# Reordering the attention tile of an RWKV-6 and ternary feed-forward kernel: norms last in each chunk, bonus product behind the first mask, projections over four banks

## The diff under test

On VectorE, `norm1` and `norm2` of the chunk before now come after the chunk's four mix operations and its weight work. `times_b(m)`, the bonus product of the next tile, moves from the end of `part_b` to right behind the first mask, and the second mask moves ahead of the first output add. On TensorE, the four w units and the four r units go through banks 2, 3, 0, 1 instead of 0, 1, 0, 1, and their waits follow: the first two w units wait for both masks of the tile before (banks 2 and 3 hold its scores), the other two for the first two output adds.

```diff
+U_BANK = [2, 3, 0, 1]
...
     w_evac, r_evac (ScalarE):
-                              bank(u % 2), AF.Exp, scale=-1.0).then_inc(s_re, 1)
+                              bank(U_BANK[u]), AF.Exp, scale=-1.0).then_inc(s_re, 1)
...
     part_a (VectorE):
                     state(n, c + 1)
-                    if c >= 1:
-                        norm1(n, c - 1)
                     kind, a = "kkvv"[c], 4 * (c % 2)
                     if m < NT:
-                        mix(kind, m, a, a + 2)
-                    if c >= 1:
-                        norm2(n, c - 1)
-                    if m < NT:
-                        mix(kind, m, a + 2, a + 4)
+                        mix(kind, m, a, a + 4)
                     if n == Q0 and c == 0:
                         w_scales()
                     if c >= 1:
                         q_chunk(n)
+                        norm1(n, c - 1)
+                        norm2(n, c - 1)
...
     part_b (VectorE):
                     mask(m, 0)
+                    times_b(m)
                     if n < 0:
                         mask(m, 1)
...
                 if n >= 0:
+                    if m < NT:
+                        mask(m, 1)
                     for u in range(4):
                         o_add(n, u)
-                        if u == 1 and m < NT:
-                            mask(m, 1)
                         if m + 1 < NT:
                             mix("r", m + 1, 2 * u, 2 * u + 2)
                         if u < 3:
                             q_chunk(n)
                 elif m + 1 < NT:
                     mix("r", m + 1, 0, 8)
-                if m < NT:
-                    times_b(m)
...
     w_unit (TensorE):
-                if u >= 2:
-                    t.wait_ge(s_w, 4 * m + u - 1)
-                elif m >= 2:
-                    t.wait_ge(v_x1, 4 * (m - 2) + u + 1)
-                elif m == 1:
-                    t.wait_ge(s_v, u + 3)
+                if u < 2 and m >= 1:
+                    t.wait_ge(v_mask, 2 * m)
+                if u >= 2 and m >= 2:
+                    t.wait_ge(v_x1, 4 * (m - 2) + u - 1)
+                elif u >= 2 and m == 1:
+                    t.wait_ge(s_v, u + 1)
...
-                    i = t.matmul(bank(u % 2), a[:, kc, g * 128:(g + 1) * 128],
+                    i = t.matmul(bank(U_BANK[u]), a[:, kc, g * 128:(g + 1) * 128],
...
     r_unit (TensorE):
-                if u < 2:
-                    t.wait_ge(s_w, 4 * m + u + 3)
-                else:
-                    t.wait_ge(s_re, 4 * m + u - 1)
+                t.wait_ge(s_w, 4 * m + u + 1)
...
     args (TensorE):
-                elif m >= 1:
-                    t.wait_ge(v_mask, 2 * m)
+                else:
+                    t.wait_ge(s_re, 4 * m + 2)
```

More of the change, by code:

```diff
@@ L406, in w_evac @@
                     sc.wait_ge(p_args, 8 * m)
-                sc.activation(lp[:, g, hf * 512:(hf + 1) * 512], bank(u % 2), AF.Exp, scale=-1.0
+                sc.activation(lp[:, g, hf * 512:(hf + 1) * 512], bank(U_BANK[u]), AF.Exp, scale=-1.0
                               ).then_inc(s_w, 1)
@@ L995, in r_unit @@
                     for kc in range(8):
-                        i = t.matmul(bank(u % 2)[:, h * 256:(h + 1) * 256],
+                        i = t.matmul(bank(U_BANK[u])[:, h * 256:(h + 1) * 256],
                                      W["r"][:, kc, rc * 128:(rc + 1) * 128], a[:, kc, :],
```

## The program it belongs to

```python
# x: (16, 2048, 1024); 16 heads of 64
h = layernorm(x)
# xr, xk, xv, xw: tm * h + (1 - tm) * (h one token earlier)
r = sigmoid(xr @ W_r.T)
k = xk @ W_k.T
v = xv @ W_v.T
w = -softplus(-(xw @ W_w.T)) - 0.0001
# per head and token, s is a 64 x 64 state:
#   o = r @ (s + exp(u + k)[:, None] * v[None, :])     the second term is the bonus
#   s = exp(w)[:, None] * s + k[:, None] * v[None, :]
o = ((o - mean(o)) * rsqrt(var(o) + 1e-5) * ln_w + ln_b) * r
x = x + o @ W_o.T
h = layernorm(x)
# act_quant: 8-bit rounding by row; weight_quant: rounding to -1, 0, 1 times a scale of the tensor
g = silu(act_quant(h) @ weight_quant(w_gate).T) * (act_quant(h) @ weight_quant(w_up).T)
x = x + act_quant(g) @ weight_quant(w_down).T
```

## Where the time went without the edit

| what | before |
|---|---|
| time, median of 3 runs | 2543.52 us (2540.58 to 2547.21) |
| time of the profiled execution | 2540.75 us |
| its span on the slowest core | 2539.2 us |
| TensorE (PE) busy over the span | 2217.0 us (87%) |
| VectorE (DVE) busy over the span | 1531.8 us (60%) |
| ScalarE (ACT) busy over the span | 958.3 us (38%) |
| PE / DVE / ACT busy in 120 to 560 us (mostly the tiles with sums) | 377.19 / 330.63 / 261.37 of 440 us |
| PE / DVE / ACT busy in 560 to 1120 us (mostly the tiles with quantizing) | 434.00 / 428.34 / 345.67 of 560 us |
| PE / DVE / ACT busy in 1300 to 2539 us (feed-forward) | 1225.76 / 620.76 / 278.02 of 1239 us |

### Its profile

How to read it: one execution, slowest core, us unless ns; L and a number is a source line. 1 busy time by engine, 2 the same in 40 slices (tenths; PEclk the granted TensorE clock), 3 DMA queues, 4 the chain that set the end, 5 groups by cost and what they waited for, 6 DMA issues and landing times.

```text
span 2539.2 us, 43288 instructions; the slowest of 8 cores (2527.1 to 2539.2 us)
## 1 busy us (share of the span) xinstructions
PE 2217.0 (87%) x15746; PEld 1173.1 (46%) x15746; DVE 1531.8 (60%) x2740; ACT 958.3 (38%) x1534; POOL 167.8 (7%) x304
## 2 busy tenths in 40 slices
PE   3587888888877777865999999999999999999998
PEld 1355555555544444543444444444444444444443
DVE  4577777776777777864554545454545454555552
ACT  3255555556665556662221212121222222121210
POOL 1011111101111111220000000000000000000000
PEclk9699998989888888886999999999999999999999
DMA  9966676664666665566122221212131212121221
GB/s 191 161 167 163 185 181 183 187 168 117 176 168 166 173 180 166 175 180 215 33 59 61 54 71 44 71 42 71 42 71 42 71 42 71 42 71 44 69 53 47
DMA packets 300769, 284.07 MB, mean 112 GB/s; under 512 B 240912, under 2 KB 245264, under 8 KB 300560
## 3 DMA queue, kind: packets, MB, share of 16 engines
q1 hardware_dynamic: 262992, 155.46, 25.0%
q0 software_dynamic: 37568, 125.85, 18.7%
HBM read 184.79 MB, written 46.14 MB: 91 GB/s over the span
## 4 chain that ended last, share of the span: by engine, by line
PE 62%; DVE 12%; DMA 8%; issue 7%; ACT 5%; DVEq 2%; SPq 2%; ACTq 2%; POOL 0%; POOLq 0%
PE ps L1235 28%; PE ps L1246 17%; PE ps L978 4%; PE ps L996 4%; DVE mix L665 3%; DMA x<-x 2%; SPq L265 2%; PE ps L1037 1%; PE ps L1147 1%; ACTq L468 1%; DVE bst L632 1%; PE ps L1150 1%; DVE stg L590 1%; DMA stg<-wgt 1%; PE ps L1065 1%
## 5 line engine op out<-in xcount | busy, mean ns | idle before, releaser
L551 ACT ACTIVATE sil<-ps,dqg 128x512 f32<-128x512 f32 x256 | 173.9, 686 | 887.3 <-PE ps L1235 885.1
L1235 PE MATMUL ps<-wg_s,hqT 128*128 128x512 fp8e4 x2048 | 483.9, 379 | 4.9 <-DVE xres L772 2.2
L1235 PE MATMUL ps<-wu_s,hqT 128*128 128x512 fp8e4 x2048 | 483.9, 379 | 0.0
L1246 PE MATMUL ps<-wd_s,gqT 128*128 128x512 fp8e4 x2048 | 448.6, 380 | 7.0 <-DMA gqT<-gqb 7.0
L911 DVE SCALAR_TENSOR_TENSOR gu<-ps,dqu,sil 128x512 f32<-128x512 f32 x256 | 191.9, 750 | 308.3 <-PE ps L1235 227.3
L1246 PEld LDWEIGHTS ps<-wd_s,gqT 128*128 128x128 bf16 x2048 | 200.4, 98 | 250.1 <-issue 9.3
L1235 PEld LDWEIGHTS ps<-wg_s,hqT 128*128 128x128 bf16 x2048 | 199.1, 98 | 250.6 <-issue 12.8
L1235 PEld LDWEIGHTS ps<-wu_s,hqT 128*128 128x128 bf16 x2048 | 200.0, 98 | 241.9
L978 PE MATMUL ps<-Ww,mix 128*128 128x512 bf16 x512 | 162.1, 475 | 80.6 <-DVE xres L772 47.2
L665 DVE SCALAR_TENSOR_TENSOR mix<-dx,cf_s,xT 128x256 bf16<-128x256 bf16 x512 | 217.6, 479 | 2.8 <-PE ps L978 0.5
L914 DVE TENSOR_REDUCE gmx<-gu 128x1 f32<-128x512 f32 x256 | 175.6, 686 | 24.7 <-issue 1.8
(11 more groups left out here) (109 smaller groups left out, 2793.0 us busy)
## 6 DMA issues: line engine op xcount, KB each, us to landing
stg<-wgt POOLq DMA_DIRECT2D x64, 512.0 KB, 6.0
stg<-wut POOLq DMA_DIRECT2D x64, 512.0 KB, 5.8
stg<-wdt POOLq DMA_DIRECT2D x64, 512.0 KB, 5.0
xin<-x SPq DMA_DIRECT2D x32, 512.0 KB, 6.1
xres<-x SPq DMA_DIRECT2D x32, 512.0 KB, 7.2
x<-xres SPq DMA_DIRECT2D x32, 512.0 KB, 3.9
x<-x SPq DMA_DIRECT2D x32, 512.0 KB, 5.1
out<-x SPq DMA_DIRECT2D x32, 512.0 KB, 3.2
```

The lines of the kernel that those rows point to most:

```text
L551: sc.activation(sil[fc % 2][:], bank(fc % 2), AF.Silu, scale=dqg[:, g % 2:g % 2 + 1]).then_inc(s_sil, 1)
L1235: i = t.matmul(bank(b), hqT[g % 2][:, kc, :], w[:, kc, fc * 512:(fc + 1) * 512], start=(kc == 0), stop=(kc == 7))
L1246: i = t.matmul(bank(4 + hf), gqT[:, kc, :], wd[:, kc, hf * 512:(hf + 1) * 512], start=(kc == 0), stop=(kc == 31))
```

## Measured

Change in run time: -1.6%.

The kernel became faster: the ratio to the time before is 0.9835 with a 95% interval of 0.9807 to 0.9864, or about 42 us of 2543.78 (0.0165 x 2543.78), which puts the time at about 2502 us. The median over all runs, 2524.78 us, holds disturbed ones that lie higher; the undisturbed runs took 2496.36, 2503.95 and 2505.49 us. The profiled execution took 2496.36 us, with core spans from 2468.6 to 2494.8 us. The trace of before comes from core 6; core 6 is read here too, with a span of 2471.5 against 2539.2 us. That is one of the shortest spans after the change, and 15.0 us of the difference lie ahead of its first tile (its first copy of the bonus factors, `bS`, starts at 90.2 instead of 105.2 us; over all profiled executions that start scatters from 86.7 to 107.4 us), so core 6 shows the mechanism and not the size of the gain.

The account below looks back on a forecast made before the run. VectorE was taken to set the attention loop's tile boundary. Per boundary 5.6 us won less 1.6 us taken back left about 4 us, at 15 boundaries 60 us, so 2484 us was predicted, range 2460 to 2512 us.

Parts of the forecast that it names:

- 15 boundaries between tiles at 4 us: Attention loop: about 4 us saved at each of 15 tile boundaries, 60 us in all.
- 5.6 us per boundary leave the path: TensorE at the tile boundary: first output chunk (2.45 us) and second w unit (3.15 us) no longer lie on the path.
- The 1.6 us taken back for a slow restart: TensorE still pauses before the next state and restarts slowly (w unit 3.15 to 3.57 us against 1.90): 1.6 us lost per boundary.
- the norms' place would bring nothing: Norms behind the mixes fill VectorE's waits for rstd, which TensorE's units outlast: counted as nothing.
- The strongest way to the other side: TensorE sets the boundary; later first w unit paid 15 times, about 50 us, giving 2595 us; slower by over 0.3%: 0.05.
- the feed-forward stage did not change: Feed-forward stage: claimed to stay unchanged.

## Afterwards

### Why the prediction was mostly right, and 60 us became 42

The change was forecast at 60 us faster (2484 us, range 2460 to 2512). The ratio of 0.9835 (0.9807 to 0.9864) stands for 42 us, or about 2502 us, inside the range. The forecast was 15 boundaries between tiles at 4 us, 5.6 won less 1.6 taken back. The traces show 14 boundaries at about 3.1 us (43.2 us over all tiles, mean of the eight cores). That it came this close owes something to luck: the win was put too high, the loss was counted where there was none, and one gain was left out.

**The main cause is the place of the bonus product.** At the end of the tile it held up the first output chunk on TensorE, and behind that chunk the second w unit, until VectorE was done with the tile; 115.8 us of such waits stood in the profile. Moving the product alone to right behind the first mask gave a ratio of 0.9843 (0.9818 to 0.9868), against 0.9835 for the whole change, and made the attention tiles 35.3 us shorter of the whole change's 43.2 (mean of the eight cores). Moving only the norms gave 0.9989 (0.9975 to 1.0002), changing only the banks 0.9994 (0.9969 to 1.0019).

**The step that was mis-sized: "5.6 us per boundary leave the path".** It counted the chunk and the second w unit in full, taking VectorE to be done with the tile when the chunk began. What they held up was the next state matmul (TensorE's first step of the next chunk's state), and in the quantizing tile read that came 4.63 us after VectorE's state operation before and 0.83 us after it now: 3.8 us. The chunk had begun at 861.76 us, 0.80 us before the state operation at 862.56, since it was released by the first half of the product while VectorE still worked on the second; and the state matmul follows the state operation by 0.83 us now that nothing stands between them. Work behind a released wait counts on the path only from where the next thing it holds up could have started. Over the six quantizing tiles of all cores the mean is 4.79 us before and 0.83 after.

**The 1.6 us taken back for a slow restart were right in the quantizing tiles, and only there.** In the one read TensorE still pauses ahead of the state matmul, and from there to the decay arguments, its first work for the next tile's decays, it took 20.82 us instead of 19.24 (mean over these tiles 20.99 instead of 19.27). The third w unit ran at a granted clock of 0.61 and took 3.02 us; before it ran at 1.00 and took 1.90. Of the two levels, 1.2 and 2.4 GHz, it now gets the low one for most of its time. Before, the chunk and the second w unit ran slowly (0.54) right ahead of the state matmul, on the path; now they run inside the pause, a second pause of 1.76 us follows, and the third unit is slow in their place. The Trainium skill, "TensorE: Matmul & The Clock Gate", section "Wait — 56ns, not 53.3ns?", gives 426.7 ns from start to start for matmuls of 512 columns at the low clock and 215.7 ns at the high one; the trace comes close, with 437 ns for each of the unit's eight at 0.50 (868.97 to 872.47 us, the start of the next matmul) and 217 ns at 1.00 (867.87 to 869.61). So the bonus product wins 3.8 - 1.6 = 2.2 us in the quantizing tile measured, not 4. With the product moved alone the mean of these tiles fell by 1.84 us, from 71.80 to 69.96.

**In the tiles with sums there was no slow restart.** There the state matmul came 4.85 us after the state operation before and comes 2.26 us after it now (means over seven tiles of all cores), and from it to the decay arguments TensorE took 19.44 us before and 19.18 after: nothing is taken back. These tiles became 3.0 us shorter, 63.90 to 60.91, and the product alone gives all of that (60.89).

**A gain that was not counted: the second mask's new place.** VectorE stood 2.37 us in each such quantizing tile for ScalarE's weight chunk, because ScalarE first applied the layer norm (2.37 us, released by VectorE just before) and only then went to the chunk. The mask, 1.22 us long, now runs inside that wait, and 1.24 us of it are left. With the bonus product moved alone the wait was still 2.37 us and the quantizing tiles took 69.96 us on the mean; with the mask moved too they took 68.99, close to the 68.75 of the whole change. That is about 1 us in each. In the whole time the mask's share is not resolved: the two moves together gave 0.9860 (0.9829 to 0.9891).

**That the norms' place would bring nothing was right.** With the norms alone moved, VectorE's wait for rstd fell from 110.9 to 35.4 us and the time did not follow: the waits came up again at the products that need ScalarE (35.5 us) and at the state (68.1 us, up from 56.8).

**The strongest way to the other side did not come.** It was that the first w unit, held by the product and the second mask, would delay the tile, for 2595 us. The unit did wait longer, 8.63 us instead of 5.86. But in the quantizing tile read the unit, the chunk and the second unit were done 1.76 us before TensorE was given the next state, so the delay cost nothing. In the tiles with sums TensorE does set the boundary after the change: the state matmul comes 2.26 us after the state operation and not 0.83. Little of that is the price of the later unit, for with the product moved alone, where the unit still waits for the first output add, it was 2.10 us.

**Two of the 16 boundaries won nothing.** The first quantizing tile took 66.50 us before and 66.59 after; on core 6 TensorE waits there for the total of the weight sums, 11.1 us before and 10.7 after. In the last tile the wait of 18.1 us for the product became one of 19.8 us for the state; from its copy of the bonus factors to the end of the kernel it is 1418.7 us before and 1417.4 after (means of the eight cores), so the feed-forward stage did not change, as forecast.

**The cores gained differently.** From the first tile's copy of the bonus factors to the last one's core 6 took 1012.9 us before and 962.6 after, 50 us less; core 0, the slowest after the change, took 1012.3 and 972.7, 40 us less. Core 0 has two quantizing tiles at 70.1 and 70.7 us beside others at 68.2. In each VectorE waited once for the DMA that writes back an earlier quantized chunk, 1.72 us in the first and this in the second:

```profile
691.79 0.69 DVE L600 TENSOR_SCALAR q<-stg 128x1024 fp8e4<-128x1024 f32 x1 [1.76 <-DMA g<-q]
```

What made these transfers late is open. So is the rest of the whole change beyond the product and the mask: 68.99 against 68.75 us in the quantizing tiles is within what one execution of each can tell, and the second mask was not moved without the product.

### What to carry to other kernels

When an engine waits for the last operation of another engine's tile, look for the earliest point at which that operation's inputs are there: here a 2.35 us product could run right behind the first mask, some 23 us before its turn (931.91 - 907.91 - 1.21), and moving it was worth 1.6% of the kernel by itself. Size the gain at the next thing that the stalled work holds up (4.63 us to 0.83 us), not by the length of the stalled work (5.6 us) or of the wait (115.8 us). Do so for each kind of tile: the slow restart cost 1.7 us in the quantizing tiles and nothing in those with sums. A wait total that falls, as VectorE's wait for the norms' rstd did by 75 us with the norms alone moved (ratio 0.9989), can be worth nothing: the engine may only stand at its next wait instead.

### What the runs showed of the hardware that was not expected

In the quantizing tiles, shortening TensorE's pauses did not bring the higher clock to the path. A unit after a pause of 8.63 us ran at 0.50, and after the following work and a second pause of 1.76 us the next unit still had only 0.61. The same unit before, with 5.43 us of work at a clock of 0.54 ahead of it and no pause between, had 1.00. In 47 of the 48 such tiles after the change (six on each of eight cores) the stretch from the state matmul to the decay arguments was over 20.4 us; before it was at most 19.5 in all 48. A second pause alone does not decide it: with the product and the second mask moved, six of 48 such tiles had pauses of 1.09 to 1.58 us and the stretch still took 19.2 us. What does was not isolated.
